# A decay recurrence on eight cores: one running product of decays in place of a table of coefficients, one transpose a block, far products over two blocks

## The chip, the cores and the metric

The kernel is one program on 8 NeuronCores of a Trainium2 chip. Each core runs the first part of the work for all 16 batches and then its own 2 batches. The metric is the device time in microseconds of the slowest core. The profile shows one execution on the slowest core, core 0.

## The reference, cut to what matters

The model is a decoder of two layers with 16 batches, 128 tokens and 128 channels. Its first layer has a wide attention, then a cross-attention step that is a recurrence over the tokens, then a gated product; its second layer has two attentions and a mixture of experts. The change touches the recurrence only. It is this, for each batch, with `W` a 128 x 128 matrix that starts as a product of the context, `x_t` the token and `lr` = 1/128:

```
for t in range(128):
    y_t = sigmoid(W @ x_t)
    W   = (1 - lr * y_t**2) * W + lr * outer(y_t, x_t)      # one decay for each output channel
```

With `a_s` = 1 - lr * y_s**2, and `d_t` the product of all `a_s` up to `t`, the argument of the sigmoid at token t is `d * (W0 x_t + lr * sum over s < t of (y_s / d_s) * (x_s . x_t))`, with `d` the product before t. Nothing but the products `x_s . x_t`, the outputs `y_s` and the decays is needed, and `W` is never built.

## The kernel before

`wide_attention` computes the first attention. `recurrence` comes next, and `own_batches` does the rest. Each of them is a set of instruction streams written by hand, one for an engine, that wait for each other by semaphores; a stage ends when all engines, SyncE (SP) with its DMA issues too, have come to its end.

`recurrence` has two stages. The first prepares: it transposes the tokens into `XTt`, builds `W0 x_t` as two parts (`W0X`), and all products `x_s . x_t` times lr in `GF`, rows by s. At its end SP writes the 15 diagonal pieces of `GF` (8 rows by 8 columns by 16 batches each) to `gstore` in HBM (L596), from where SP loads them again, spread to all partitions, as `GW` for one block at a time (L780).

The second stage is a loop over 16 blocks of C = 8 tokens (k, with j = k % 2). In a block the 8 steps are serial. Step s:

- ScalarE (ACT) takes the sigmoid of `PN` into `YC` (L900) and its square into `sq` (L905).
- VectorE (DVE) computes the next argument of the sigmoid with one scan (L965) from `YC` and `W`, a bank of PSUM that holds, for the tokens of the block still to come, their sums. It then forms the new products (`gt`, L977), decays the rows of `W` that are left (L981, output `rec_W`), decays the coefficients of the tokens done so far (L981, output `rec_YC`, growing from 16 elements to 128), and adds `gt` to `W` (L993).

`coefs` in `YC`, column 3, are these coefficients: each `y_s`, decayed by every step after it. Row 0 is the product of the decays of the block.

Between two blocks the sums for the next one are built. TensorE (PE) transposes the coefficients (L822, `ctp`), ACT copies them (L894, `cTk`), PE multiplies them by the masked products `gm` (L826, `np`), and DVE adds what came from all earlier blocks (L952, L953). The latter is `t0` (L943): the bank `rp` times row 0. `rp` holds everything in units that are not decayed. To feed it, GpSimd (POOL) divides the coefficients by row 0 (`RA`, L948, `U`, L764), PE transposes `U` (L834), ACT copies it (L910), and PE multiplies it by `gm` (L844, L868). What lies further back comes from `UT`, rows of all earlier blocks that SP has copied there (L790), times `GF` (L864): 16 products, one a batch, all in the odd slots of PE. `keep_clock` (L139) issues filler products on constant data.

GpSimd also masks the products (`gm`, L753 and L757, in even slots) and copies the 8 outputs of a block to `YT` (L768). These are the functions that the diff touches:

Of the kernel before, what the change touches and what calls it, by code (L numbers as in the profile page):

```python
# [12 lines left out]
ALU = mybir.AluOpType  # L13
# [47 lines left out]
def decoder_program(nc, a, out):  # L61
    with ExitStack() as ctx:
# [470 lines left out]
        gstore = nc.dram_tensor("gstore", (NBLK, C, B, C), F32, kind="Internal").ap()  # L533

        def recurrence(XTt, YT, more_loads):
# [3 lines left out]
             gb_ready, gb_kept, far_ready, ct_ready, ct_kept, near_ready, t0_ready, u_ready, ut_ready, ut_kept,  # L539
             p_ready, pr_ready, y_ready, yt_ready, sq_ready, gt_ready, q_ready, fin_ready, ra_ready, zero_ready, next_ready,  # L540
             c_loaded) = [s_(w) for w in (
                 "far_gram_ready far_gram_kept rp_ready rpb_ready gram_ready gram_kept masked_ready prod_ready "
                 "gb_ready gb_kept far_ready ct_ready ct_kept near_ready t0_ready u_ready ut_ready ut_kept "
                 "p_ready pr_ready y_ready yt_ready sq_ready gt_ready q_ready fin_ready ra_ready zero_ready next_ready "
# [11 lines left out]
            with ExitStack() as scope:  # L556
# [8 lines left out]
                GF = lsb("GF", [P, B, S + 2 * C])  # L565
                UT = lsb("UT", [P, B, D])
                YC = lsb("YC", [P, 2, 1 + C, B, 4])
                prod = lsb("prod", [P, NG])
                GW = lsb("GW", [P, GRING, C, B, C])
                coefs = lambda j, rows: YC[:, j, rows, :, 3]  # L570
# [5 lines left out]
                with ExitStack() as inner:  # L576
# [11 lines left out]
                    def _(sp):  # L588
# [6 lines left out]
                        for k in range(1, NBLK):  # L595
                            sp.dma_start(gstore[k], GF[C * k:C * k + C, :, C * k:C * k + C]).then_inc(g_stored[k > GFIRST], 16)  # L596

                    @block.gpsimd
                    def _(pool):
# [5 lines left out]
                        nc.gpsimd.memset(coefs(1, 0), 1.0)  # L605
                        nc.gpsimd.memset(YC[:, :, 1:, :, 0], 0.0)
                        nc.gpsimd.memset(YC[:, :, 1:, :, 1], -LR)
# [4 lines left out]
                        nc.gpsimd.memset(GF[:, :, S:S + 2 * C], 0.0)  # L612
# [73 lines left out]
                    def _(dve):  # L686
# [37 lines left out]
                cTk = lsb("cTk", [P, 2, D])  # L724
                uTk = lsb("uTk", [P, 2, D])
                PN = lsb("PN", [P, B, 4])
                t0 = lsb("t0", [P, C, B])
                sq = lsb("sq", [P, 2, B])
                gt = lsb("gt", [P, 2, C - 2, B])
                RA = lsb("RA", [P, B])  # L730
                U = lsb("U", [P, C, B])
                rp = lps("rp", [P, B, 2 * C])
                np_ = lps("np", [P, C, B])
                ctp, utp = lps("ctp", [P, D]), lps("utp", [P, D])
# [11 lines left out]
                def _(pool):  # L746
                    def slot(k, j):
# [12 lines left out]
                        if k < NBLK - 2:  # L760

                            pool.wait_ge(ra_ready, k + 1)
                            need(pool, ut_ready, k)
# [4 lines left out]
                        nc.gpsimd.tensor_copy(YT[:, C * k:C * k + C, :], fresh(j, slice(1, 1 + C))).then_inc(yt_ready, 1)  # L768
# [4 lines left out]
                def _(sp):  # L773
                    def window(k):

                        sp.wait_ge(g_stored[k > GFIRST], 16 * (GFIRST if k <= GFIRST else NBLK - 1 - GFIRST))
                        if k > GRING:
                            sp.wait_ge(gt_ready, (C - 2) * (k - GRING + 1))
                            sp.wait_ge(next_ready, k - GRING + 1)
                        sp.dma_start(GW[:, k % GRING].rearrange("p s b t -> p (s b t)"),  # L780
                                     gstore[k].rearrange("s b t -> (s b t)").unsqueeze(0).to_broadcast([P, C * B * C])
# [16 lines left out]
                def _(pe):  # L798
# [16 lines left out]
                    def slot(k, j):  # L815
# [11 lines left out]
                        if j == 0:  # L827
                            grams(k, 0)
# [945 lines left out]
```

## Time and profile before

| what | us |
|---|---|
| median of 3 runs | 574.99 (574.62 to 575.08) |
| the profiled execution | 576.22 |
| its span on core 0, the slowest | 574.4 |
| spans of the other seven cores | 567.6 to 572.3 |

The span is from the first to the last instruction, and the profiled execution is 1.8 us longer. The stages of the span: wide attention to about 234 us, preparation of the recurrence to 253.4, a stretch in which only DMAs are issued to 264.8, the 16 blocks to 430, own batches to the end. All times below are in microseconds from the start of the span unless marked ns.

### The profile page before, as it was taken

To read this page: it belongs to the slowest core of one execution; us is meant where nothing else is said; L and a number is where in the kernel's file an instruction comes from. 1 tells how busy PE (TensorE), PEld (TensorE's weight loads), DVE (VectorE), ACT (ScalarE), POOL (GpSimd) and SP (SyncE) were. 2 spreads that over 40 slices of the span, in tenths; PEclk is the share of its full clock that TensorE was granted. 3 is DMA by queue.
4 is the path that set the end of the run, shared out by engine and by line. 5 is a ranking of instruction groups with operands and counts; after the bars stand their busy time and mean duration, and the time that the engine had idled before them with its cause. 6 is when DMAs were issued, how large, how long until landed. Compare 5 with 4: busy or idle time off the path is not lost. (4 is left out here: it accounts for less than half of the span.)

```text
span 574.4 us, 9762 instructions; the slowest of 8 cores (567.6 to 574.4 us)
## 1 busy us (share of the span) xinstructions
PE 473.6 (82%) x2481; PEld 371.5 (65%) x2481; DVE 417.0 (73%) x1838; ACT 366.3 (64%) x1248; POOL 144.5 (25%) x181
## 2 busy tenths in 40 slices
PE   6999999999999999752367867977948369898996
PEld 3777888888888887541155765875844236655894
DVE  1699888999999997533777777777777785353665
ACT  2699999999999999412444344444444527383762
POOL 0244334434433334311111111112103562000000
PEclk8899999999999999976577576566588768897899
DMA  8770000000000000433012112113000000000000
GB/s 167 202 223 1 1 1 2 1 2 0 2 1 1 2 2 1 115 130 112 5 43 84 42 42 84 45 39 120 1 0 2 0 1 1 0 2 1 0 2 10
DMA packets 10919, 21.39 MB, mean 37 GB/s; under 512 B 4428, under 2 KB 7184, under 8 KB 10096
## 3 DMA queue, kind: packets, MB, share of 16 engines
q1 hardware_dynamic: 10784, 20.25, 12.4%
q10 hardware_dynamic: 80, 0.52, 0.4%
q8 instruction: 20, 0.33, 0.2%
q14 instruction: 35, 0.29, 0.2%
HBM read 19.79 MB, written 0.19 MB: 35 GB/s over the span
## 5 line engine op out<-in xcount | busy, mean ns | idle before, releaser
L394 ACT ACTIVATE a_P<-a_E,a_least 128x128 f32<-128x128 f32 x256 | 100.0, 396 | 0.0
L241 POOL TENSOR_TENSOR a_P<-a_P,a_rl 128x512 f32<-128x512 f32 x64 | 66.6, 1040 | 122.7 <-DVE a_rl L485 122.7
L900 ACT ACTIVATE rec_YC<-rec_PN 128x32 f32<-128x32 f32 x128 | 29.8, 233 | 60.0 <-DVE rec_PN L965 40.9
L492 DVE CUSTOM_DVE_ANT_0 a_E<-a_sp,causal 128x128 f32<-128x128 f32 x256 | 58.0, 283 | 0.2 <-PE a_sp L146 0.2
L444 DVE TENSOR_TENSOR a_ZL<-a_zp,a_ZH 128x512 fp32r<-128x512 f32 x57 | 39.5, 692 | 18.5 <-ACT a_ZH L380 16.6
L394 ACT ACTIVATION_READ_ACCUMULATOR a_P<-a_E,a_least 128x1 f32 x256 | 49.3, 193 | 0.0
L511 DVE TENSOR_TENSOR a_PTL<-a_tp,a_PTH 128x512 fp32r<-128x512 f32 x64 | 43.6, 682 | 3.2 <-ACT a_PTH L420 3.0
L523 DVE TENSOR_TENSOR a_OL<-a_op,a_OH 128x512 fp32r<-128x512 f32 x64 | 43.6, 682 | 1.0 <-ACT a_OH L426 1.0
L981 DVE SCALAR_TENSOR_TENSOR rec_YC<-rec_sq,rec_YC 128x16 f32<-128x16 f32 (+7 forms) x128 | 39.7, 310 | 5.8 <-ACT rec_sq L905 5.8
L965 DVE TENSOR_TENSOR_SCAN rec_PN<-rec_YC,rec_W 128x64 f32<-128x64 f32 x112 | 32.2, 287 | 14.1 <-ACT rec_YC L900 3.3
L864 PEld LDWEIGHTS rec_rp<-rec_GF,rec_UT 128*128 128x128 f32 x192 | 42.3, 334 | 0.0
L426 ACT CAST a_OH<-a_op 128x512 fp32r<-128x512 f32 x64 | 37.7, 590 | 6.1 <-PE a_op L146 3.1
L864 PE MATMUL rec_rp<-rec_GF,rec_UT 128*128 128x16 f32 x192 | 41.2, 365 | 0.0
L329 PE MATMUL a_tp<-ident,a_P 128*128 128x128 f32 x256 | 38.5, 272 | 0.7 <-POOL a_P L241 0.7
L822 PE MATMUL rec_ctp<-ident,rec_YC 128*128 128x128 f32 x15 | 7.3, 484 | 37.5 <-DVE rec_YC L981 37.4
L420 ACT CAST a_PTH<-a_tp 128x512 fp32r<-128x512 f32 x64 | 37.8, 591 | 0.3 <-PE a_tp L329 0.3
L329 PEld LDWEIGHTS a_tp<-ident,a_P 128*128 128x128 f32 x256 | 31.7, 141 | 9.2 <-POOL a_P L241 1.5
L380 ACT CAST a_ZH<-a_zp 128x512 fp32r<-128x512 f32 x57 | 33.4, 586 | 2.3 <-PE a_zp L146 2.3
L764 POOL TENSOR_TENSOR rec_U<-rec_YC,rec_RA 128x128 f32<-128x128 f32 x14 | 7.1, 504 | 101.5 <-DVE rec_RA L948 101.5
L905 ACT ACTIVATE rec_sq<-rec_YC 128x16 f32<-128x16 f32 x128 | 29.4, 230 | 4.1
L822 PEld LDWEIGHTS rec_ctp<-ident,rec_YC 128*128 128x128 f32 x15 | 3.0, 199 | 44.4 <-DVE rec_YC L981 44.4
L144 PE MATMUL a_op<-a_PTH,a_XSH 128*128 128x512 f32 x64 | 30.8, 481 | 0.3 <-DVE a_PTL L511 0.2
(326 smaller groups left out, 1338.8 us busy)
## 6 DMA issues: line engine op xcount, KB each, us to landing
rec_GW<-gstore SPq DMA_DIRECT2D x15, 512.0 KB, 3.7
DWT<-in_dwT SPq DMA_DIRECT2D x1, 1664.0 KB, 9.8
GP<-in_gpT SPq DMA_DIRECT2D x1, 1664.0 KB, 9.7
UP<-in_upT SPq DMA_DIRECT2D x1, 1664.0 KB, 13.2
CTXT<-in_ctxT SPq DMA_DIRECT2D x1, 1024.0 KB, 7.4
XT<-in_xT SPq DMA_DIRECT2D x1, 768.0 KB, 9.8
rec_UT<-rec_uTk SPq DMA_DIRECT2D x12, 64.0 KB
CTXT<-in_wk ACTq DMA_DIRECT2D x1, 512.0 KB, 5.7
```

The lines of the kernel that those rows point to most:

```text
L241: nc.gpsimd.tensor_tensor(Pb[:, n % 3], Pb[:, n % 3], rl[:, n % 2, :].unsqueeze(2).to_broadcast([P, HU, S]), ALU.mult).then_inc(pn_ready, 1)
L329: ins = nc.tensor.transpose(tp[n % 2][:, h, :], Pb[:, n % 3, h, :], ident[:])
L380: nc.scalar.copy(ZH[:, m // 4 % 2, m % 4], z_bank(m)[:]).then_inc(zh_ready, 1)
L394: ins = nc.scalar.activation(Pb[:, n % 3, h, :], Eb[:, n % 2, h, :], ACT.Exp, scale=-1.0, bias=least[:, n % 2, h:h + 1], accum_out=total[: ...
L420: nc.scalar.copy(PTH[:, n % 2], tp[n % 2][:]).then_inc(pth_ready, 1)
L426: nc.scalar.copy(OH[:, n // 4 % 2, :, n % 4, :], op[n % 2][:]).then_inc(oh_ready, 1)
L444: nc.vector.tensor_tensor(ZL[:, m // 4 % 2, m % 4], z_bank(m)[:], ZH[:, m // 4 % 2, m % 4].bitcast(F32), ALU.subtract).then_inc(zl_ready, 1)
L492: ins = nc.vector.tensor_tensor_reduce(Eb[:, n % 2, h, :], sp[n % 2][:, h, :], nmask[:], 1.0, MOST, ALU.add, ALU.min, accum_out=least[:, n ...
L511: nc.vector.tensor_tensor(PTL[:, n % 2], tp[n % 2][:], PTH[:, n % 2].bitcast(F32), ALU.subtract).then_inc(ptl_ready, 1)
L523: nc.vector.tensor_tensor(OL[:, n // 4 % 2, :, n % 4, :], op[n % 2][:], OH[:, n // 4 % 2, :, n % 4, :].bitcast(F32), ALU.subtract).then_in ...
L864: ins = nc.tensor.matmul(rp[:, b, :], UT[:, b, :], GF[:, b, bass.ds(C * k + C, 2 * C)], start=False, stop=False, skip_group_check=True)
L981: decay = lambda to, src, m: nc.vector.scalar_tensor_tensor(to, square.to_broadcast([P, m, B]), 1.0, src, ALU.subtract, ALU.mult, reverse0 ...
```

## The change

Of each block only the outputs `y_s` and one running product of decays, `DC`, are kept; the product isn't reset between blocks. The coefficients of the block are then all `y_s / DC_s`, which is `U`. So the transpose `ctp`, its copy, the product `np`, the sum `t0` and the reciprocal of row 0 are gone. `U` is made on DVE now, in two parts: the reciprocals of 6 rows after the scan of step 6, that of 2 rows after the last decay, and a product with `y` for each. All sums of a block stand in one bank, `rp[w % 2]` (two banks, one for each pair of blocks w), and are scaled by `DC` of the last step when DVE reads them. The far products are issued for a pair of blocks, 8 batches in each slot. There are 10 fillers in even slots and 30 in odd ones where 40 stood in even ones. `GF` and `GW` have the batch as their innermost index.

```diff
-                GF = lsb("GF", [P, B, S + 2 * C])
+                GF = lsb("GF", [P, S + 2 * C, B])
-                            sp.dma_start(gstore[k], GF[C * k:C * k + C, :, C * k:C * k + C]).then_inc(g_stored[k > GFIRST], 16)
+                            sp.dma_start(gstore[k], GF[C * k:C * k + C, C * k:C * k + C, :]).then_inc(g_stored[k > GFIRST], 16)
-                            nc.vector.tensor_scalar(GF[:, four(q), 0:S], fgp[q][:], LR, None, ALU.mult).then_inc(far_gram_kept, 1)
+                            nc.vector.tensor_scalar(GF[:, 0:S, four(q)].rearrange("p t b -> p b t"), fgp[q][:], LR, None, ALU.mult).then_inc(far_gram_kept, 1)
...
# PE
+                    def from_block(k, w, halves, parts):
+                        return nc.tensor.matmul(rp[w % 2][:, :, C * halves.start:C * halves.stop], uTk[:, k % 2, :],
+                                                gm[k % 2][:, parts, :].rearrange("p h (t b) -> p b (h t)", b=B),
+                                                start=False, stop=True, skip_group_check=True)
+                    def far(k, w, batches):
+                        for half_ in ut_landed:
+                            pe.wait_ge(half_, 8 * k)
+                        for b in batches:
+                            ins = nc.tensor.matmul(rp[w % 2][:, b, :], UT[:, b, :], GF[:, 2 * C * w:2 * C * w + 2 * C, b],
+                                                   start=False, stop=False, skip_group_check=True)
                     def slot(k, j):
-                            pe.wait_ge(fin_ready, C * k)
-                            nc.tensor.transpose(ctp[:], coefs(1 - j, slice(1, 1 + C)).rearrange("p s b -> p (s b)"),
-                            nc.tensor.matmul(np_[:], cTk[:, 1 - j, :], gm[1 - j][:, 0, :], start=True, stop=True).then_inc(near_ready, 1)
+                            pe.wait_ge(u_ready, k)
                             nc.tensor.transpose(utp[:], U[:].rearrange("p s b -> p (s b)"), ident[:]).then_inc(ut_ready, 1)
+                            from_block(k - 1, w, slice(j, j + 1), slice(0, 1)).then_inc(near_ready, 1)
...
# DVE, between two blocks
-                            nc.vector.tensor_tensor(t0[:], rp[:, :, C * j:C * j + C].rearrange("p b t -> p t b"),
-                                                    coefs(1 - j, slice(0, 1)).to_broadcast([P, C, B]), ALU.mult).then_inc(t0_ready, 1)
-                                nc.vector.reciprocal(RA[:], coefs(1 - j, 0)).then_inc(ra_ready, 1)
-                            nc.vector.tensor_tensor(PN[:, :, 3], np_[:, 0, :], t0[:, 0, :], ALU.add).then_inc(p_ready, 1)
-                            nc.vector.tensor_tensor(both(1), twice(np_[:, 1:C, :]), twice(t0[:, 1:C, :]), ALU.add).then_inc(pr_ready, 1)
+                            nc.vector.tensor_tensor(PN[:, :, 3], sums[:, 0, :], decayed, ALU.mult).then_inc(p_ready, 1)
+                            nc.vector.tensor_tensor(both(1), twice(sums[:, 1:C, :]),
+                                                    twice(decayed.unsqueeze(1).to_broadcast([P, C - 1, B])), ALU.mult).then_inc(pr_ready, 1)
# DVE, in step s
+                            if s == C - 2 and k < NBLK - 1:
+                                reciprocals(slice(0, C - 2))
                             dve.wait_ge(sq_ready, C * k + s + 1)
-                                decay(coefs(j, slice(0, s + 1)), coefs(j, slice(0, s + 1)), s + 1).then_inc(fin_ready, 1)
+                            before = DC[:, j, s - 1:s, :] if s else DC[:, 1 - j, C - 1:C, :]
+                            nc.vector.scalar_tensor_tensor(DC[:, j, s:s + 1, :], square, 1.0, before,
+                                                           ALU.subtract, ALU.mult, reverse0=True).then_inc(d_ready, 1)
+                            if s == C - 2 and k < NBLK - 1:
+                                scaled(slice(0, C - 2), 1)
+                            if s == C - 1 and k < NBLK - 1:
+                                reciprocals(slice(C - 2, C))
+                                scaled(slice(C - 2, C), 2).then_inc(u_ready, 1)
# POOL
-                            nc.gpsimd.tensor_tensor(U[:], coefs(j, slice(1, 1 + C)), RA[:].unsqueeze(1).to_broadcast([P, C, B]),
-                                                    ALU.mult).then_inc(u_ready, 1)
```

On DVE, from the scan of step 6 to the first scan of the next block, before (the scan is printed as SCALAR_TENSOR_TENSOR rec_PN):

```order
L965 SCALAR_TENSOR_TENSOR rec_PN<-rec_YC,rec_W 128x64
L981 SCALAR_TENSOR_TENSOR rec_YC<-rec_sq,rec_YC 128x112
L981 SCALAR_TENSOR_TENSOR rec_YC<-rec_sq,rec_YC 128x128
L943 TENSOR_TENSOR rec_t<-rec_rp,rec_YC 128x128
L948 RECIPROCAL rec_RA<-rec_YC 128x16
L952 TENSOR_TENSOR rec_PN<-rec_np,rec_t 128x16
L953 TENSOR_TENSOR rec_W<-rec_np,rec_t 128x112x2
```

and the same place now:

```order
L948 SCALAR_TENSOR_TENSOR rec_PN<-rec_YC,rec_W 128x64
L930 RECIPROCAL rec_RA<-rec_DC 128x96
L971 SCALAR_TENSOR_TENSOR rec_DC<-rec_sq,rec_DC 128x16
L936 TENSOR_TENSOR rec_U<-rec_YC,rec_RA 128x96
L971 SCALAR_TENSOR_TENSOR rec_DC<-rec_sq,rec_DC 128x16
L930 RECIPROCAL rec_RA<-rec_DC 128x32
L936 TENSOR_TENSOR rec_U<-rec_YC,rec_RA 128x32
L923 TENSOR_TENSOR rec_PN<-rec_rp,rec_DC 128x16
L924 TENSOR_TENSOR rec_W<-rec_rp,rec_DC 128x112x2
```

Five instructions ahead of the transpose of PE (from the last scan on) stand where two stood, and two behind it where four stood.

On PE, an odd slot and the even slot behind it in the middle of the loop, before:

```order
L822 MATMUL rec_ctp<-ident,rec_YC 128x128
L826 MATMUL rec_np<-rec_gm,rec_cTk 128x128
L810 MATMUL rec_rp<-rec_W0XH,rec_identR 128x256
L811 MATMUL rec_rp<-rec_W0XL,rec_identR 128x256
L864 MATMUL rec_rp<-rec_GF,rec_UT 128x16 x2
L834 MATMUL rec_utp<-ident,rec_U 128x128
L864 MATMUL rec_rp<-rec_GF,rec_UT 128x16 x14
L868 MATMUL rec_rp<-rec_gm,rec_uTk 128x256
...
L803 MATMUL rec_gp<-XTt 128x384
L834 MATMUL rec_utp<-ident,rec_U 128x128
L803 MATMUL rec_gp<-XTt 128x256
L844 MATMUL rec_rp<-rec_gm,rec_uTk 128x16x8
L139 MATMUL rec_ctp<-still 128x128 x40
```

and an odd slot with the even one behind it now:

```order
L827 MATMUL rec_utp<-ident,rec_U 128x128
L806 MATMUL rec_rp<-rec_gm,rec_uTk 128x16x8
L806 MATMUL rec_rp<-rec_gm,rec_uTk 128x256
L815 MATMUL rec_rp<-rec_GF,rec_UT 128x16 x8
L139 MATMUL rec_fill<-still 128x128 x30
...
L793 MATMUL rec_gp<-XTt 128x384
L793 MATMUL rec_gp<-XTt 128x256
L806 MATMUL rec_rp<-rec_gm,rec_uTk 128x16x8
L801 MATMUL rec_rp<-rec_W0XH,rec_identR 128x256
L802 MATMUL rec_rp<-rec_W0XL,rec_identR 128x256
L139 MATMUL rec_fill<-still 128x128 x10
L815 MATMUL rec_rp<-rec_GF,rec_UT 128x16 x8
```

Each slot has one transpose now, the far products are split between the two, and fillers end the odd slot. On SP the 15 stores of the diagonal pieces have another shape. Before:

```order
L591 DMA GP<-in_gpT 128x3328
L591 DMA UP<-in_upT 128x3328
L596 DMA gstore<-rec_GF 128x1x8 x15
L780 DMA rec_GW<-gstore 128x1024 x3
L790 DMA rec_UT<-rec_uTk 8x16x128 x2
```

and now:

```order
L591 DMA GP<-in_gpT 128x3328
L591 DMA UP<-in_upT 128x3328
L596 DMA gstore<-rec_GF 8x128 x15
L770 DMA rec_GW<-gstore 128x1024 x3
L780 DMA rec_UT<-rec_uTk 8x16x128 x2
```

A store was 128 runs of 8 elements in three dimensions and is 8 rows of 128 elements in two.

## Rows read from the trace of the kernel before

**Rows 1.** Busy time of each engine, the stretch before the blocks

```profile
253.40:264.80 11.40, 0.00 (x0) 0.00 (x0) 0.00 (x0) 0.00 (x0) 0.00 (x0) 0.58 0.08 5
```

**Rows 2.** SP's DMA issues by time: start, duration, instruction

```profile
236.30 0.33 SPq L589 DMA_DIRECT2D rec_same<-in_same  x1
253.40 10.63 SPq L596 DMA_DIRECT2D gstore<-rec_GF  x15
```

**Rows 3.** ACT copies of one size, output in order and with stride

```profile
L679 ACT COPY XT<-ln_tp 128x512 f32<-128x512 f32 x4 | 2.4, 604 | 4.6 <-PE ln_tp L649 4.6
L680 ACT COPY XTt<-ln_tp 128x512 f32<-128x512 f32 x4 | 4.2, 1041 | 0.0
```

**Rows 4.** Who waited for whom in the blocks: us in total, times, longest

```profile
ACT rec_YC L900 <- DVE rec_PN L965: 40.9, 83, 1.0
DVE rec_PN L965 <- ACT rec_YC L900: 3.3, 8, 1.9
```

**Rows 5.** Timeline between blocks 8 and 9: start, duration, engine, instruction

```profile
357.07 0.34 DVE L981 SCALAR_TENSOR_TENSOR rec_YC<-rec_sq,rec_YC 128x112 f32<-128x112 f32 x1
...
357.77 0.38 DVE L981 SCALAR_TENSOR_TENSOR rec_YC<-rec_sq,rec_YC 128x128 f32<-128x128 f32 x1 [0.37 <-ACT rec_sq L905]
...
358.21 0.49 PE L822 MATMUL rec_ctp<-ident,rec_YC 128*128 128x128 f32 x1 [2.83 <-DVE rec_YC L981]
...
360.02 0.19 DVE L952 TENSOR_TENSOR rec_PN<-rec_np,rec_t 128x16 f32<-128x16 f32 x1 [1.29 <-PE rec_np L826]
360.12 0.39 DVE L953 TENSOR_TENSOR rec_W<-rec_np,rec_t 128x224 f32<-128x224 f32 x1
...
360.60 0.29 DVE L965 TENSOR_TENSOR_SCAN rec_PN<-rec_YC,rec_W 128x64 f32<-128x64 f32 x1
```

**Rows 6.** DVE groups by shape: busy us, mean ns of one

```profile
L981 DVE SCALAR_TENSOR_TENSOR rec_YC<-rec_sq,rec_YC 128x96 f32<-128x96 f32 x16 | 5.2, 324 | 0.0
L981 DVE SCALAR_TENSOR_TENSOR rec_YC<-rec_sq,rec_YC 128x16 f32<-128x16 f32 x16 | 2.9, 183 | 0.0
L948 DVE RECIPROCAL rec_RA<-rec_YC 128x16 f32<-128x16 f32 x14 | 3.5, 247 | 0.0
```

**Rows 7.** The reciprocal of 4 elements: ns min/median/max

```profile
L485 DVE RECIPROCAL a_rl<-a_total x64: 143/168/173, 26.8 to 226.1; 128x4 f32<-128x4 f32 x64
```

**Rows 8.** Timeline, step 5 of block 8

```profile
356.26 0.17 DVE L981 SCALAR_TENSOR_TENSOR rec_W<-rec_sq,rec_W 128x16 f32<-128x16 f32 x1
...
356.34 0.32 DVE L981 SCALAR_TENSOR_TENSOR rec_YC<-rec_sq,rec_YC 128x96 f32<-128x96 f32 x1
...
356.58 0.19 DVE L993 TENSOR_TENSOR rec_W<-rec_W,rec_gt 128x32 f32<-128x32 f32 x1
```

**Rows 9.** Timeline, DVE and POOL in steps 1 and 2 of block 8

```profile
351.89 1.00 POOL L753 TENSOR_TENSOR rec_gm<-rec_graw,rec_same 128x384 f32<-128x384 f32 x1 [2.78 <-ACT rec_graw L915]
...
352.54 0.48 DVE L977 TENSOR_TENSOR rec_gt<-rec_GW,rec_YC 128x64 f32<-128x64 f32 x1
...
352.85 0.77 POOL L757 TENSOR_TENSOR rec_gm<-rec_graw,rec_same 128x256 f32<-128x256 f32 x1
...
353.07 0.65 DVE L981 SCALAR_TENSOR_TENSOR rec_YC<-rec_sq,rec_YC 128x48 f32<-128x48 f32 x1
```

**Rows 10.** Timeline, start of block 15

```profile
420.56 0.39 PE L822 MATMUL rec_ctp<-ident,rec_YC 128*128 128x128 f32 x1 [3.26 <-DVE rec_YC L981]
...
421.99 0.19 DVE L952 TENSOR_TENSOR rec_PN<-rec_np,rec_t 128x16 f32<-128x16 f32 x1 [1.07 <-PE rec_np L826]
```

**Rows 11.** The transposes: ns min/median/max, first and last start

```profile
L822 PE MATMUL rec_ctp<-ident,rec_YC x15: 390/490/494, 275.6 to 420.6; 128*128 128x128 f32 x15
```

**Rows 12.** Busy time by stretch; the column behind POOL is the granted clock

```profile
358.20:360.00 1.80, 1.34 (x5) 1.08 (x6) 0.54 (x2) 0.27 (x1) 0.85 (x2) 0.50 0.00 0
420.50:422.00 1.50, 1.00 (x9) 0.83 (x10) 0.39 (x2) 0.27 (x1) 0.00 (x0) 1.00 0.00 0
```

**Rows 13.** The far products of an odd slot, by the page's part 5

```profile
L864 PE MATMUL rec_rp<-rec_GF,rec_UT 128*128 128x16 f32 x192 | 41.2, 365 | 0.0
```

More of the change, by code:

```diff
@@ L848, in slot @@
+                            if w + 1 < NBLK // 2:
+                                ins = w0x(w + 1)
+                                if w == 0:
+                                    ins.then_inc(far_ready, 1)
+                                else:
+                                    keep_clock(fill[:], 10, D)
+                                    far(k, w + 1, range(0, B // 2))
                             return
                         if k == NBLK - 1:
-                            keep_clock(ctp[:], 60, D)
+                            keep_clock(fill[:], 60, D)
@@ L852, in slot @@
                             return
-                        if first_pair:
-                            transpose_u()
-                        pe.wait_ge(t0_ready, k)
-                        ins = w0x(bass.ds(C * k + C, 2 * C))
-                        if not first_pair:
-                            for half_ in ut_landed:
-                                pe.wait_ge(half_, 8 * (k - 1))
-                            for b in range(B):
-                                if b == 2:
-                                    transpose_u()
-                                ins = nc.tensor.matmul(rp[:, b, :], UT[:, b, :], GF[:, b, bass.ds(C * k + C, 2 * C)],
-                                                       start=False, stop=False, skip_group_check=True)
@@ L866, in slot @@
-                        ins.then_inc(far_ready, 1)
-                        pe.wait_ge(ut_kept, k)
-                        nc.tensor.matmul(rp[:], uTk[:, 0, :], gm[0][:, 1:3, :].rearrange("p h (t b) -> p b (h t)", b=B),
-                                         start=False, stop=True, skip_group_check=True).then_inc(rp_ready, 1)
+                        from_block(k - 1, w + 1, slice(0, 2), slice(1, 3)).then_inc(rp_ready, 1)
+                        if w:
+                            far(k - 1, w + 1, range(B // 2, B)).then_inc(far_ready, 1)
@@ L891, in slot @@
                         if not first_block:
-                            act.wait_ge(ct_ready, k)
-                            nc.scalar.copy(cTk[:, 1 - j, :], ctp[:]).then_inc(ct_kept, 1)
+                            act.wait_ge(ut_ready, k)
+                            need(act, ut_landed[1 - j], min(8 * (k - 2 + j), 8 * FAR))
+                            nc.scalar.copy(uTk[:, 1 - j, :], utp[:]).then_inc(ut_kept, 1)
                         for s in range(C):
@@ L899, in slot @@
                                 need(act, yt_ready, k - 1)
[L900 removed]
+                            nc.scalar.activation(YC[:, j, s, :, 2:4], PN[:, :, 3].unsqueeze(2).to_broadcast([P, B, 2]),
                                                  ACT.Sigmoid).then_inc(y_ready, 1)
                             act.wait_ge(y_ready, C * k + s + 1)
[L904 to L910 removed]
+                            need(act, d_ready, C * k + s - 1)
+                            nc.scalar.activation(sq[:, s % 2], YC[:, j, s, :, 2], ACT.Square, scale=LR ** 0.5).then_inc(sq_ready, 1)
                             if j == 0 and s in (1, 2):
@@ new lines, in reciprocals, with scaled @@
+                        def reciprocals(rows):
+                            dve.wait_ge(d_ready, C * k + rows.stop)
+                            nc.vector.reciprocal(RA[:, rows, :], DC[:, j, rows, :]).then_inc(ra_ready, 1)
+                        def scaled(rows, halves):
+                            dve.wait_ge(ra_ready, 2 * k + halves)
+                            need(dve, ut_ready, k)
+                            return nc.vector.tensor_tensor(U[:, rows, :], fresh(j, rows), RA[:, rows, :], ALU.mult)
```

120 lines of the change are left out of this document (46 added, 74 removed).

## The prediction

> **What bounds the kernel now.** I read the stages first. In the 11.4 us ahead of the blocks no engine computes anything [rows 1]. SP's own timeline says why: the 15 stores of the diagonal pieces take 10.63 us to issue, 0.71 us each, where a plain 128 x 128 load took 0.33 [rows 2]. So this stretch is bound by SP's issues.
>
> Then the blocks, by who waited for whom. ACT waited 83 times for the scan of DVE, 40.9 us in all, while DVE waited for the sigmoid in 8 scans only, 3.3 us of which 1.9 are one wait at the start [rows 4]. Inside a block DVE is the bound: what shortens its row of instructions between two scans shortens the step.
>
> Between two blocks it is a chain over engines. In rows 5 DVE has some 0.70 us to spare between the start of the instruction behind the last scan (357.07) and the arrival of the last square (357.77). From there everything is on the path: the last decay of the coefficients, the transpose at 358.21, copy and product, DVE's first sum at 360.02, the wide sum behind it, which ends at 360.51, and the first scan at 360.60. There are 15 such passages, 10.4 us apart ((420.6 - 275.6) / 14) [rows 11]. What is added between 357.77 and 358.21, or past the 0.70 us of slack, is paid 15 times.
>
> **The change part by part.** The sum is made against the profiled execution, 576.22 us; the median of the runs is 1.23 lower.
>
> *The tail of a block, +12.8.* The transpose waits for `U` now, and `U` wants reciprocals. A reciprocal of 16 elements took 247 ns [rows 6], one of 4 elements 168 ns in the median, 143 at least and 173 at most [rows 7]. That is between 6.2 ((247 - 173) / 12) and 8.7 ns ((247 - 143) / 12) for each element more; the ordinary decay goes from 183 ns at 16 elements to 324 at 96, 1.8 ns an element. I take 7. Then 96 elements cost 0.247 + 80 x 0.007 = 0.81 us and 32 cost 0.36. On the times of rows 5: reciprocal of 96 from 357.07 to 357.88; the small decay of step 6 lies beside its end; the product of 96 elements, 0.32 like the decay of that width, from 357.93, and the next instruction starts 0.08 before its end, as in rows 8: 358.16 for the last decay, 0.39 later than before. Then 0.18 for the decay of 16 elements, 0.36, 0.21 for a product of 32 (183 ns and 16 x 1.8), and some 0.05 after each: PE starts at 359.06, not 358.21. That is 0.85 a passage, times 15. Below, with 1.8 ns an element, it is 0.39; above, with 8.7, 1.01.
>
> The Trainium skill, "VectorE: DVE Perf Modes", section "First, the fixed hardware budget", says that the reciprocal is an iterative division that repeats 8 times. With the clock on the same page (0.96 GHz) my estimate from it is 8.3 ns an element, 0.97 a passage and 1.8 us more in all; the rows allow that.
>
> *Shorter steps, -4.0.* The growing decay of coefficients becomes one of 16 elements. In step 5 the decay of `rec_W` ends at 356.43, but the sum starts at 356.58, because the decay of 96 elements stands between them [rows 8]. With 16 elements it can start at 356.48: 0.10. The steps with 80, 64 and 48 gain 1.8 ns x 16 = 0.03 less each, and the first ones nothing, since there the sum already waits for `rec_W`. With step 5 that is 0.22 to 0.27; I take 0.25, times 16 blocks. Step 6 gains nothing on the path. The last block also ends on a decay of 16 instead of 128 elements: -0.2.
>
> *Copies and products, -0.7.* The chain transpose, copy, product, first sum has the same members and widths (`U` for the coefficients), so it costs what it did, 1.81 us [rows 5]. The second transpose and its copy are gone. That copy stood on ACT between step 0's square and step 1's sigmoid; it is why 7 scans waited for ACT, (3.3 - 1.9) / 7 = 0.2 each [rows 4]. About half of that is left, since the sum ahead of it would release the scan little earlier: 7 x 0.1.
>
> *POOL beside DVE, +2.8.* In an even slot two DVE instructions are stretched until POOL's masking ends: 0.48 for 64 elements (0.27 by rows 6) and 0.65 for 48 (0.24), 0.62 together [rows 9]. Both read two tensors in SBUF. Step 1 starts its sigmoid earlier now, so POOL's 1.00 us starts up to 0.6 earlier, at about the start of step 1's `gt`, and the second, 0.77, at about the next small decay. If both are met at the start, 1.77 is lost instead of 0.62. So 0 to 1.15 a pair of blocks; I take 0.4, times 7, as a stalled DVE also delays what POOL's next instruction would meet.
>
> The Trainium skill, "SBUF — State Buffer", section "SBUF: two separate sides", has it that GpSimd and VectorE lock one port pair for a whole instruction, a two-input VectorE instruction against a GpSimd one that reads SBUF. Rows 9 agree. By this rule it also matters which comes first, and the sum by its worst case would be 5.2 us longer than mine.
>
> *The wide sum, +0.8.* It reads `rp` with a stride where `np` was in order. On ACT a strided output took 1041 ns for 512 elements against 604 [rows 3], 0.9 ns an element; for 112 that would be 0.10, and below it is nothing. I take 0.05, times 15: the first scan waits for this sum.
>
> *The clock of PE, -1.4.* At block 15 the granted clock was the upper level (1.00, 2.4 GHz), and transpose to first sum took 421.99 - 420.56 = 1.43; at block 9 it was 0.50 (1.2 GHz), and it took 1.81 [rows 5, 10, 12]. The median transpose, 490 ns, is that of the lower level [rows 11]. So a passage is worth 0.38. Fillers now end the odd slots, close to the next transpose; in the slot ahead of block 15 there are none left, so that one may be lost. Ends: +0.4 and -5.3. I take about half of the 7 even passages.
>
> *PE's queue, 0.* The far products took 41.2 / 192 = 0.215 a pass [rows 13], 6.9 us an odd slot. Halved, 3.4 us lie in each slot, behind the near product (about 1.7 after the transpose). With the other products and fillers I come to 9.5 in either slot, of more than 10. The 8 in an even slot wait for SP's copy of the block before, which is issued behind the copy on ACT, some 5 us ahead of need. If that cover is gone, each us is paid 6 times.
>
> *SP's issues, -4.9.* The stores are two-dimensional now like the load with 0.33. With the 0.05 between two, 0.38 in place of 0.71, times 15; no engine works beside them, so all of it is gained. Ends: 0 if shape doesn't matter, -4.9. The value is the nearest row's.
>
> *The write of `GF`, +0.9.* DVE writes it with stride. By the pair of rows 3, 0.44 for 512 elements, and the last two of four on the path. Ends 0 and 1.8.
>
> Sum: 12.8 - 4.0 - 0.2 - 0.7 + 2.8 + 0.8 - 1.4 - 4.9 + 0.9 = +6.1, so 582.3 for a profiled execution and 581.0 for the median. Nothing outside the recurrence moves.
>
> **The rivals.**
>
> *The reciprocal is cheap when it is long.* No row shows one over 16 elements. At 1.8 ns an element the tail costs 0.39, 6.9 us less: 574.1, not slower than before. It decides at (12.8 - 6.1) / 15 = 0.45 a passage, which is 2.8 ns an element (0.096 us of tail for each ns). Against it: both ends of rows 7 give over 6. Chance 0.17.
>
> *PE's clock stays up.* With all 14 lower passages at the upper level, -5.3 instead of -1.4: 577.1. For it: the fillers, closer to the transposes. Against it: sparse far products precede the odd transposes. Chance 0.13.
>
> *POOL meets DVE as before.* Then 578.2. It depends on a tenth of a us in the start of the masking. Chance 0.10.
>
> *The steps don't get shorter*, because the sum waits for something else than the order on DVE; then the small decay does nothing it is made for: 585.0. Rows 8 speak against it. Chance 0.07.
>
> *SP's stores cost what they did*: 585.9. Chance 0.05.
>
> **How the numbers follow.** The forecast, with its terms within their ends, has 0.48: 581.0, on its own 577 to 585. What a measurement of this kernel can tell from no change is about 0.2%, 1.15 us. The first rival spreads over both sides of the time before, and several terms may each be 1 to 2 us better: faster 0.22, within 0.2% 0.12, slower 0.66. The range leaves out 1 in 10 on each side: it reaches below the cheap reciprocal, 572.5, and above the costly one of 8.7 ns (+2.4) with stalls a little over those taken, 586.0.
>
> **What would show it.** The reciprocal of 96 elements at 0.8 and that of 32 at 0.36 us. Last square to transpose 1.3 us, where 0.44 stood. Steps 2 to 5 shorter by 0.02 to 0.10. SP's 15 stores in 5.7 us. `GF`'s writes over 1.1 us. DVE's stretched instructions in even blocks, their sum against 0.62. The transpose's 390 or 490 ns says at which clock. What would make it wrong above all: a price of the long reciprocal under 3 ns an element.

## The result, and the profile after

The changed kernel is slower: 580.26 us median of 4 runs (579.3 to 581.3) against 575.04 (574.62 to 575.97) for the kernel before in the same comparison. The ratio is 1.0089, with an interval from 1.0067 to 1.0111. Forecast were 581.0 and a range from 572.5 to 586.0. The profiled execution took 580.6 us, with a span of 578.1 on core 1, the slowest; the other spans lie between 573.3 and 577.7.

The passage between two blocks comes first, from the last scan of block 8's row to the first scan of block 9 (as in [rows 5]). This is the timeline of the kernel after: start, duration, engine, instruction.

```profile
345.74 0.29 DVE L948 TENSOR_TENSOR_SCAN rec_PN<-rec_YC,rec_W 128x64 f32<-128x64 f32 x1
345.95 0.73 DVE L930 RECIPROCAL rec_RA<-rec_DC 128x96 f32<-128x96 f32 x1
...
346.59 0.20 DVE L971 SCALAR_TENSOR_TENSOR rec_DC<-rec_sq,rec_DC 128x16 f32<-128x16 f32 x1
346.71 0.32 DVE L936 TENSOR_TENSOR rec_U<-rec_YC,rec_RA 128x96 f32<-128x96 f32 x1
346.95 0.16 DVE L971 SCALAR_TENSOR_TENSOR rec_DC<-rec_sq,rec_DC 128x16 f32<-128x16 f32 x1
347.14 0.35 DVE L930 RECIPROCAL rec_RA<-rec_DC 128x32 f32<-128x32 f32 x1
347.53 0.21 DVE L936 TENSOR_TENSOR rec_U<-rec_YC,rec_RA 128x32 f32<-128x32 f32 x1
...
347.79 0.47 PE L827 MATMUL rec_utp<-ident,rec_U 128*128 128x128 f32 x1 [1.30 <-DVE rec_U L936]
348.31 0.27 ACT L879 COPY rec_uTk<-rec_utp 128x128 f32<-128x128 f32 x1 [1.75 <-PE rec_utp L827]
...
348.72 0.77 PE L806 MATMUL rec_rp<-rec_gm,rec_uTk 128*128 128x128 f32 x2 [0.45 <-ACT rec_uTk L879]
...
349.52 0.18 DVE L923 TENSOR_TENSOR rec_PN<-rec_rp,rec_DC 128x16 f32<-128x16 f32 x1 [1.78 <-PE rec_rp L806]
349.61 0.39 DVE L924 TENSOR_TENSOR rec_W<-rec_rp,rec_DC 128x224 f32<-128x224 f32 x1
...
350.09 0.29 DVE L948 TENSOR_TENSOR_SCAN rec_PN<-rec_YC,rec_W 128x64 f32<-128x64 f32 x1
```

From the scan to the transpose DVE is busy all the time but for some 0.1 us: 347.79 - 345.74 = 2.05. Before it was 1.35: in [rows 5] the row behind the scan starts at 357.07, 0.21 after it as here, and the transpose at 358.21. That is 0.70 more. From transpose to first sum it takes 1.73 where 1.81 stood, and from there to the scan 0.57 as before.

The groups of the new instructions, by shape, in the blocks: busy us, mean ns of one, idle before.

```profile
L930 DVE RECIPROCAL rec_RA<-rec_DC 128x96 f32<-128x96 f32 x15 | 10.9, 726 | 0.0
L930 DVE RECIPROCAL rec_RA<-rec_DC 128x32 f32<-128x32 f32 x15 | 5.3, 353 | 0.5
L971 DVE SCALAR_TENSOR_TENSOR rec_DC<-rec_sq,rec_DC 128x16 f32<-128x16 f32 x128 | 25.7, 201 | 0.8 <-ACT rec_sq L890 0.6 <-issue 0.3
L960 DVE TENSOR_TENSOR rec_gt<-rec_GW,rec_YC 128x80 f32<-128x80 f32 x15 | 9.5, 635 | 0.0
L923 DVE TENSOR_TENSOR rec_PN<-rec_rp,rec_DC 128x16 f32<-128x16 f32 x15 | 2.8, 186 | 26.0 <-PE rec_rp L806 26.0
```

The 635 ns in the fourth row is a mean over two kinds of block. In odd ones such a product takes 0.28; in even ones POOL stretches it. This is the timeline of steps 1 and 2 of an even block, as in [rows 9]:

```profile
351.36 1.00 POOL L750 TENSOR_TENSOR rec_gm<-rec_graw,rec_same 128x384 f32<-128x384 f32 x1 [4.60 <-ACT rec_graw L895]
...
351.48 1.04 DVE L960 TENSOR_TENSOR rec_gt<-rec_GW,rec_YC 128x80 f32<-128x80 f32 x1
...
352.44 0.72 POOL L754 TENSOR_TENSOR rec_gm<-rec_graw,rec_same 128x256 f32<-128x256 f32 x1
352.44 0.23 DVE L967 SCALAR_TENSOR_TENSOR rec_W<-rec_sq,rec_W 128x80 f32<-128x80 f32 x1
352.58 0.60 DVE L971 SCALAR_TENSOR_TENSOR rec_DC<-rec_sq,rec_DC 128x16 f32<-128x16 f32 x1
```

Each masking is met near its start: 0.76 and 0.43 lost, where 0.62 was lost in all in [rows 9].

SP's issues by time, core 1, as in [rows 2], and then the same tile on core 1 and on core 0 (ns min/median/max):

```profile
234.99 0.33 SPq L589 DMA_DIRECT2D rec_same<-in_same  x1
...
253.83 6.77 SPq L596 DMA_DIRECT2D gstore<-rec_GF  x15
```

```profile
L596 SPq DMA_DIRECT2D gstore<-rec_GF x15: 303/420/422, 253.8 to 260.2; - x15
```

```profile
L596 SPq DMA_DIRECT2D gstore<-rec_GF x15: 289/295/304, 253.9 to 258.6; - x15
```

`GF`'s writes on DVE took 1018 ns each in the first of the next two rows, and 689 in the kernel before in the second:

```profile
L695 DVE TENSOR_SCALAR rec_GF<-rec_fgp 128x512 f32<-128x512 f32 x4 | 4.1, 1018 | 4.6 <-PE rec_fgp L639 4.6
```

```profile
L695 DVE TENSOR_SCALAR rec_GF<-rec_fgp 128x512 f32<-128x512 f32 x4 | 2.8, 689 | 3.9 <-PE rec_fgp L639 3.9
```

**Where the time went.** The two slowest cores, core 0 before and core 1 after, differ by 3.7 us of span. Up to the first store the kernel after is 0.4 later (253.83 against 253.40), the stores give back 3.9, from them to the first transpose it is 0.1 more, from the first to the fifteenth transpose 6.9 more (151.87 against 144.93), and behind that 0.1. So all of the loss lies in the blocks. Worked out from the timelines of both, the means of the four parts of a block are these (the last part, the steps, goes from the first scan of a block to its last; even: with masking; at the lower clock of PE unless it says otherwise):

| us | last scan to transpose | to first sum | to first scan | the steps, to the last scan | blocks |
|---|---|---|---|---|---|
| before, odd | 1.35 | 1.81 | 0.57 | 6.27 | 7 |
| before, even | 1.37 | 1.81 | 0.57 | 6.96 | 7 |
| after, odd | 2.06 | 1.72 | 0.57 | 5.96 | 7 |
| after, even | 2.14 | 1.73 | 0.57 | 7.10 | 4 |
| after, even, upper clock | 2.05 | 1.48 | 0.57 | 7.08 | 3 |

Over the 14 intervals: 14 x 0.70 + 0.35 (one passage, the second, is that much longer) = +10.2 for the tail, 14 x -0.09 = -1.2 for the chain behind the transpose, 3 x -0.25 = -0.8 for the clock, 7 x -0.31 = -2.2 for odd steps and 7 x 0.14 = +1.0 for even ones. That is +7.0, which accounts for the 6.9 above.

### The profile page after: what moved, and what is told of

Same layout as the page of the kernel before. It is cut to its first block and busy times, and to the rows that moved or that the text cites. A ratio compares the mean times of both kernels' runs of the same rounds, so it can differ in the third digit from the quotient of the medians.

```text
span 578.1 us, 9703 instructions; the slowest of 8 cores (573.3 to 578.1 us)
## 1 busy us (share of the span) xinstructions
PE 466.4 (81%) x2457; PEld 368.6 (64%) x2457; DVE 423.9 (73%) x1869; ACT 364.3 (63%) x1234; POOL 138.1 (24%) x167
## 5 line engine op out<-in xcount | busy, mean ns | idle before, releaser
L444 DVE TENSOR_TENSOR a_ZL<-a_zp,a_ZH 128x512 fp32r<-128x512 f32 x57 | 39.4, 692 | 17.7 <-ACT a_ZH L380 15.9
L827 PE MATMUL rec_utp<-ident,rec_U 128*128 128x128 f32 x15 | 6.7, 446 | 53.8 <-DVE rec_U L936 53.8
L827 PEld LDWEIGHTS rec_utp<-ident,rec_U 128*128 128x128 f32 x15 | 2.6, 174 | 56.5 <-DVE rec_U L936 56.5
L815 PEld LDWEIGHTS rec_rp<-rec_GF,rec_UT 128*128 128x128 f32 x192 | 33.7, 267 | 1.9 <-issue 0.6
L139 PE MATMUL rec_fill<-still 128*128 128x128 bf16 x330 | 34.7, 297 | 0.0
L758 POOL COPY YT<-rec_YC 128x128 f32<-128x128 f32 x16 | 6.4, 401 | 116.0 <-ACT rec_YC L885 116.0
L139 PEld LDWEIGHTS rec_fill<-still 128*128 128x128 bf16 x330 | 33.1, 144 | 0.9 <-issue 0.3
L815 PE MATMUL rec_rp<-rec_GF,rec_UT 128*128 128x16 f32 x192 | 32.7, 316 | 0.4 <-DMA rec_UT<-rec_uTk 0.4
```

The lines of the kernel that those rows point to most:

```text
L139: nc.tensor.matmul(bank_ap, still[:, 0:P], still[:, 0:columns], start=True, stop=True)
L444: nc.vector.tensor_tensor(ZL[:, m // 4 % 2, m % 4], z_bank(m)[:], ZH[:, m // 4 % 2, m % 4].bitcast(F32), ALU.subtract).then_inc(zl_ready, 1)
L815: ins = nc.tensor.matmul(rp[w % 2][:, b, :], UT[:, b, :], GF[:, 2 * C * w:2 * C * w + 2 * C, b], start=False, stop=False, skip_group_check ...
```

## The experiments

Theory: the reciprocals in the tail cost some 10 us, POOL's stalls 3 to 4, the narrow decay gives 4 back, and the layout of `GF` 3 to 4. The rivals: the tail is paid for something else than the reciprocals (waits, the products); the layout gives nothing outside of this kernel; the stalls are part of any POOL work; PE's clock, or its queue, is what the new order of products costs. Each run was timed beside the kernel before, which took 575.43 us beside the first four and 575.26 beside the last four. The kernel after was timed beside one of 575.04, so a difference to the kernel after carries up to 0.4 us of this. The blocks' time is that from the first to the fifteenth transpose, over all eight cores.

**`layout_only`**: the kernel before with `GF` and `GW` innermost by batch, and nothing else.

```diff
-        sp.dma_start(gstore[k], GF[C * k:C * k + C, :, C * k:C * k + C]).then_inc(g_stored[k > GFIRST], 16)
+        sp.dma_start(gstore[k], GF[C * k:C * k + C, C * k:C * k + C, :]).then_inc(g_stored[k > GFIRST], 16)
...
-        nc.vector.tensor_scalar(GF[:, four(q), 0:S], fgp[q][:], LR, None, ALU.mult).then_inc(far_gram_kept, 1)
+        nc.vector.tensor_scalar(GF[:, 0:S, four(q)].rearrange("p t b -> p b t"), fgp[q][:], LR, None, ALU.mult).then_inc(far_gram_kept, 1)
```

> The kernel before with the new layout of GF, GW and gstore alone; the blocks are as before. The prediction's two terms are -4.9 for SP's issues and +0.9 for DVE's strided write, -4.0 together: 571.0 against 575.0. The two traces say less: on the slowest core the 15 stores took 6.77 us in place of 10.63 (-3.9), and the stretch from the load of rec_same to the first store was 18.2 us in the mean of the eight cores where it had been 15.9 (+2.4): -1.5, 573.5. If the 2.4 are chance between executions, 572 or less.

Measured: 571.7 us (571.0 to 572.49), ratio 0.9938 (0.9914 to 0.9962), 3.7 us less. The blocks took 142.7 to 144.8, as before (142.6 to 144.9). So the layout alone gains, and all of it ahead of the blocks. It lies nearer to the first expectation, 571.0, than to the second, 573.5. The stores took 5.03 us on even cores and 6.78 on odd ones, as in the kernel after; see below for `GF`'s write.

**`narrow_decay`**: the kernel before, but steps 1 to 5 decay only row 0 of the coefficients. The other rows miss these decays, which leaves that part of the computation out.

```diff
-            decay(coefs(j, slice(0, s + 1)), coefs(j, slice(0, s + 1)), s + 1).then_inc(fin_ready, 1)
+            m = 1 if s < C - 2 else s + 1
+            decay(coefs(j, slice(0, m)), coefs(j, slice(0, m)), m).then_inc(fin_ready, 1)
```

> The kernel before with the decay of the coefficients in steps 1 to 5 on row 0 alone, 16 elements in place of 32 to 96; the other rows are left undecayed in these steps, so the sums of later blocks are other numbers. Theory: the width of this instruction stands between the decay of rec_W and the sum, and 0.26 us a block are gained (0.10 in step 5, less in the others): 16 x 0.26 = 4.2 us, 570.8. Rival: the sum waits for something else and the steps stay as they are: 575.

Measured: 571.91 us, ratio 0.9942 (0.9922 to 0.9963), 3.5 us less. The steps of an odd block took 5.93 in the median where 6.18 is the median before (the table's 6.27 is a mean, with one block of 6.54 in it), those of an even one 6.65 for 6.94, with the transposed coefficients' copy on ACT still in its place. That is 0.25 to 0.29, the predicted 0.25. The kernel after has 5.93 too, so what else it takes out of ACT's row in step 1 gave nothing.

**`no_recip`**: the kernel after without its reciprocals; `U` is `y` times `DC`, in place of `y / DC`.

```diff
-        return nc.vector.tensor_tensor(U[:, rows, :], fresh(j, rows), RA[:, rows, :], ALU.mult)
+        return nc.vector.tensor_tensor(U[:, rows, :], fresh(j, rows), DC[:, j, rows, :], ALU.mult)
...
-        if s == C - 2 and k < NBLK - 1:
-            reciprocals(slice(0, C - 2))
...
-            reciprocals(slice(C - 2, C))
```

> The changed kernel without its two reciprocals a block: U is y times DC, not y divided by DC, so its numbers are others. Theory: the tail of a block is long because of the reciprocals. From the scan of step 6 on 0.20 us later the product of 96 elements starts, the last decay waits for its square again (0.70 after that), and the transpose follows 0.46 later, 1.16 in all where 1.84 stood: 15 x 0.68 = 10.2 us less than the changed kernel, 570.0. Rival: the added products and waits on DVE make the tail, with the reciprocals beside the wait for the square: 3 to 5 us less, 576.

Measured: 571.26 us, ratio 0.9923 (0.9895 to 0.9952), 9.0 less than the kernel after. The blocks took 142.0 to 143.2, against 151.45 to 151.98. Last scan to transpose fell from 2.05 to 1.38, 0.67 a passage and 10.1 for 15, almost back to 1.35; the other parts stayed. Against that, all transposes of the slowest core were at the lower clock, which takes 0.25 back for each of the 2 to 4 that had been at the upper one:

```profile
L827 PE MATMUL rec_utp<-ident,rec_U x15: 473/475/476, 271.5 to 414.7; 128*128 128x128 f32 x15
```

So it is the reciprocals, not the two products nor the waits between them. The two together last 1.08 us and cost 0.67. Part of the first lies where DVE would otherwise wait for the last square: in this run it waits 0.31 for it.

```profile
342.09 0.17 DVE L969 SCALAR_TENSOR_TENSOR rec_DC<-rec_sq,rec_DC 128x16 f32<-128x16 f32 x1 [0.31 <-ACT rec_sq L890]
```

**`no_mask`**: the kernel after, with POOL's masking cut to one column from the second pair of blocks on; the sums of the blocks miss most of their products.

```diff
+        wide = CB if k == 0 else 1
-        nc.gpsimd.tensor_tensor(gm[0][:], graw[0][:], same[:].unsqueeze(1).to_broadcast([P, 3, CB]),
+        nc.gpsimd.tensor_tensor(gm[0][:, 0:3, 0:wide], graw[0][:, 0:3, 0:wide], same[:, 0:wide].unsqueeze(1).to_broadcast([P, 3, wide]),
...
```

> The changed kernel with POOL's two masking instructions cut to one column a part from the second pair of blocks on (the masks of the first pair stay in use, so later sums are other numbers). Theory: each of the 7 later even blocks loses 1.19 us because two DVE instructions with two inputs in SBUF stand still until POOL's end: 8.3 us less than the changed kernel, 572. In the trace gt with 80 elements is back from 1.04 to 0.28 us and the small decay behind it from 0.60 to 0.17. Rival: the even blocks are longer for what else stands in them (square and copies on ACT, products on PE): less than 3 us.

Measured: 573.44 us, ratio 0.9965 (0.995 to 0.998), 6.8 less than the kernel after, where 8.3 had been expected. The steps of an even block fell from 7.08 to 5.93 in the median and are as long as those of an odd one. In the kernel before they exceeded the odd ones by 6.94 - 6.18 = 0.76; now it was 1.15. That the 0.76 too are POOL's is shown by `layout_mask` below, where even and odd steps both took 6.18. So the change adds 0.39 a pair by POOL, 2.7 us in all. The instructions that had been stretched are back at 282 and 177 ns in the mean:

```profile
L961 DVE TENSOR_TENSOR rec_gt<-rec_GW,rec_YC 128x80 f32<-128x80 f32 x15 | 4.2, 282 | 0.0
L972 DVE SCALAR_TENSOR_TENSOR rec_DC<-rec_sq,rec_DC 128x16 f32<-128x16 f32 x128 | 22.7, 177 | 0.8 <-ACT rec_sq L891 0.5 <-issue 0.2
```

**`mask_moved`**: the kernel after with the full masking, started behind `U`, while DVE waits for PE; one masking in each passage between blocks. PE's products for it and ACT's copy are a slot earlier.

```diff
-        pool.wait_ge(gram_kept, k + 1)
-        need(pool, rp_ready, k // 2)
-        nc.gpsimd.tensor_tensor(gm[0][:], graw[0][:], same[:].unsqueeze(1).to_broadcast([P, 3, CB]),
...
+    def mask(m):
+        i, n = m % 2, 3 - m % 2
+        pool.wait_ge(gram_kept, m + 1)
+        need(pool, (rp_ready, rpb_ready)[i], m // 2 + i)
+        nc.gpsimd.tensor_tensor(gm[i][:], graw[i][:], same[:].unsqueeze(1).to_broadcast([P, n, CB]),
...
+    if k < NBLK - 1:
+        need(pool, u_ready, k)
+        mask(k)
```

> The changed kernel with POOL's masking moved: each of the two instructions starts when U is done, so that it lies beside the transpose, copy and product between two blocks, where DVE waits 1.73 us, and not beside DVE's steps. The products that it masks are made and copied one slot earlier. Theory: the stall of 1.19 us in each of 7 even blocks is gone, as in the run with the masks cut down, which was 6.8 us faster than the changed kernel, and part of the one in block 0: 573.0. Rival: the masking of 1.00 us delays the passage itself (its product waits for the mask): 1 us more in each of 14 passages than that, 580 or above.

Measured: 572.76 us, ratio 0.995 (0.9933 to 0.9966), 7.5 less than the kernel after. Even steps took 5.93, as without masking. The timeline shows why the same work costs nothing in this place:

```profile
345.45 0.21 DVE L939 TENSOR_TENSOR rec_U<-rec_YC,rec_RA 128x32 f32<-128x32 f32 x1
...
345.74 0.99 POOL L749 TENSOR_TENSOR rec_gm<-rec_graw,rec_same 128x384 f32<-128x384 f32 x1 [1.06 <-DVE rec_U L939]
...
347.44 0.18 DVE L926 TENSOR_TENSOR rec_PN<-rec_rp,rec_DC 128x16 f32<-128x16 f32 x1 [1.78 <-PE rec_rp L805]
```

POOL is done at 346.73, and DVE has nothing to do until 347.44.

**`layout_mask`**: the kernel before with the two parts that paid, the layout and the masking in the passage, and without the rest of the change. The code is that of `layout_only` and `mask` above, but for the slots: behind `U` of slot k POOL calls `mask(k + 1)`, as the kernel before needs the masked products in another slot.

> The kernel before with the new layout of GF, GW and gstore and with the masking moved behind the making of U, into the passage between two blocks; nothing else of the change. By the sum of parts: 571.7 with the layout, less 0.62 in each of 7 even blocks and 0.4 in block 0: 567.0. Rival: POOL makes U first and masks behind it, 1.5 us in a passage in which DVE waits 1.8, so gt of step 0 meets it still: 570.

Measured: 566.92 us (565.97 to 569.41), ratio 0.9845 (0.9827 to 0.9863). It beats both kernels, by 8.3 and 13.3 us. The blocks took 138.0 to 138.6. Between it and `mask_moved` lie 5.8 us, and both have layout and masking alike: this is what the rest of the change costs, the running product with its single transpose and the new order on PE. Its parts are 0.70 x 15 and 0.35 once, less 0.25 x 16 for the shorter steps and 0.09 x 15 for the shorter chain, which makes 5.5. PE's clock adds to that, and the sum leaves it out: here 4 to 7 transposes of a core were at the upper level, in `mask_moved` 0 to 5, none on its slowest core.

**`more_fill`**: the kernel after with 30 fillers more, behind the far products of the even slots, ahead of the odd transposes, which were all at the lower clock.

```diff
                                     far(k, w + 1, range(0, B // 2))
+                keep_clock(fill[:], 30, D)
```

> The changed kernel with 30 more fillers behind the far products of each even slot, where PE is idle for 4.7 us ahead of the next transpose. Theory: then most odd transposes find the upper clock too, and a passage with it is 0.26 to 0.38 us shorter: 6 to 7 more passages, -1.6 to -2.7: 578. In the trace the transposes with 0.33 us are 9 or more of 15 instead of 3 or 4. Rival: the clock falls back all the same, or the passage isn't bound by it: 580.

Measured: 581.11 us, ratio 1.0099 (1.0082 to 1.0117), no gain. The clock did rise: 4 to 9 of the 15 transposes of a core were at the upper level, where there had been 2 to 4. On core 1, which had 9, the median is that of the upper level:

```profile
L827 PE MATMUL rec_utp<-ident,rec_U x15: 327/329/477, 270.5 to 420.9; 128*128 128x128 f32 x15
```

Its blocks took 150.4 us, 1.5 less than core 1 of the kernel after. But each such passage gives only 0.25, and the cores had 1 to 6 more of them than in the kernel after, not 6 to 7. And on three cores, 2, 5 and 6, one transpose started 0.67 late, as PE was still at the fillers when `U` was there. This is core 2, the slowest of this run (578.3):

```profile
333.50 3.36 PE L139 MATMUL rec_fill<-still 128*128 128x128 bf16 x30
...
335.71 0.21 DVE L937 TENSOR_TENSOR rec_U<-rec_YC,rec_RA 128x32 f32<-128x32 f32 x1
336.55 0.23 PEld L827 LDWEIGHTS rec_utp<-ident,rec_U 128*128 128x128 f32 x1
336.65 0.42 PE L827 MATMUL rec_utp<-ident,rec_U 128*128 128x128 f32 x1
```

Its last scan stood at 333.92, so scan to transpose took 2.73 instead of 2.05. The time of the kernel is that of its slowest core, and blocks of cores 2, 5 and 6 took 152.0 to 152.3. The expectation of 578 missed: the passages gained were fewer and worth no more than the lower end of its 0.26 to 0.38, and the late transposes were not in it.

**`no_fill`**: the kernel after without fillers in the blocks.

```diff
-                keep_clock(fill[:], 10, D)
-    keep_clock(fill[:], 30, D)
```

> The changed kernel without the 10 and 30 fillers of the slots (the 60 of the last slot stay). Theory: all 15 transposes come at the lower clock, which costs the 3 or 4 passages that had the upper one 0.26 us each, and the far products in even slots are slower, off the path: 581 to 582. Rival: the fillers do nothing or stand in the way: 580 or less.

Measured: 582.16 us, ratio 1.0117 (1.0101 to 1.0134). No transpose of any core was at the upper level, and the blocks took 152.5 on all eight, 0.5 to 1.1 more than with the fillers of the change:

```profile
L827 PE MATMUL rec_utp<-ident,rec_U x15: 472/473/475, 270.7 to 423.2; 128*128 128x128 f32 x15
```

So the whole of the clock between none and all 15 transposes is 15 x 0.25 = 3.8 us, and the kernel has 0.5 to 1.0 of it.

## Why the prediction came out, point by point

The sign and the time came out (forecast 581.0, measured 580.26). Of the +6.1 of the sum the profiled pair shows +4.4 and the medians +5.2. Several terms missed in size, and their errors partly cancel: the tail came out 2 us under the forecast, while the clock and the stores gave 1 us less each. That the time lies within 1 us of the forecast is in part luck.

| term | predicted | measured | from |
|---|---|---|---|
| tail of a block | +12.8 | +10.5, and 0.35 once | 0.70 x 15 |
| shorter steps | -4.0 | -4.0 | 6.18 to 5.93, `narrow_decay` |
| end of the last block | -0.2 | -0.2 | last scan to the end of the blocks, 1.29 and 1.08 |
| copies and products | -0.7 | -1.3 | 1.81 to 1.72, x 15 |
| POOL beside DVE | +2.8 | +2.7 | `no_mask`, 0.39 x 7 |
| wide sum | +0.8 | 0 | 0.57 in both, 390 and 389 ns |
| clock of PE | -1.4 | -0.4 | 3 x 0.25 against 1 x 0.38 |
| PE's queue | 0 | 0 | scan to transpose 2.05 in all but one passage |
| SP's issues | -4.9 | -3.9 | odd cores; -5.6 on even ones |
| write of `GF` | +0.9 | +0.6 to +1.6 | below |

*The tail of a block.* The mechanism was right, `no_recip` shows it; the size was off. The reciprocal of 96 elements took 726 ns instead of the 0.81 us assumed, that of 32 took 353 as expected. (726 - 353) / 64 is 5.8 ns an element, just under the lower end of the bound that [rows 6, 7] gave, 6.2. The rest is in the hand-over: the product of 96 elements started at 346.71, still beside the small decay, 0.76 behind the start of the reciprocal, where I had 0.86, and from there to the transpose it took 1.08 where I had 1.13. By the Trainium skill, "VectorE: DVE Perf Modes", section "First, the fixed hardware budget", whose 8 repeats I turned into 8.3 ns an element, the tail would be 0.97; measured here were 5.8 ns and 0.70, so that estimate was too high. The first rival, a cheap long reciprocal, needed 2.8 ns and is out.

*Shorter steps.* Right in mechanism and size. In step 5 the sum starts at 345.44, 0.13 behind the start of the small decay at 345.31; before it stood 0.24 behind that of the wide one [rows 8]. These are the rows now:

```profile
345.31 0.17 DVE L971 SCALAR_TENSOR_TENSOR rec_DC<-rec_sq,rec_DC 128x16 f32<-128x16 f32 x1
345.44 0.20 DVE L976 TENSOR_TENSOR rec_W<-rec_W,rec_gt 128x32 f32<-128x32 f32 x1
```

*Copies and products.* The term was mis-sized, and for the wrong reason. The wait of ACT in step 1 gave nothing (`narrow_decay`). Instead the chain behind the transpose is 0.09 shorter: from the start of the product to the sum it is 349.52 - 348.72 = 0.80, where it was 0.87 (359.15 to 360.02).

*POOL beside DVE.* The size is right, and the way there not quite: the two stretched instructions lose 1.19 together instead of 0.62, 0.57 more, but of this 0.39 reaches the end of the block. The Trainium skill, "SBUF — State Buffer", section "SBUF: two separate sides", has a DVE instruction with two inputs in SBUF and a GpSimd one that reads SBUF lock each other out for a whole instruction. The trace agrees: DVE's product started 0.12 behind POOL's masking and ended 0.16 behind its end, at 1.04 us for an instruction of 0.28, and `mask_moved` got 7.5 us back with the same instructions in another place. I had named this as a cost, but not asked where POOL's work would cost nothing. Of what was tried it gained most without taking anything out.

*The wide sum.* 389 ns against 390: the stride of its input in PSUM cost nothing, and the price that I took from a strided output doesn't hold for a strided input.

*The clock of PE.* The count of even passages came out (half of 7 were taken, 2 to 4 of a core had the upper level, 3 on the slowest); what failed is the price, and the lost passage of block 15, which stood among the ends and not in the sum. The upper level is worth 0.25 a passage now, not 0.38. At it the product, from its start to the sum, took 421.99 - 421.39 = 0.60 before and takes 392.52 - 391.83 = 0.69 now, while at the lower level it went from 0.87 to 0.80; so the clock is worth 0.11 in this product where it was worth 0.27. The product reads `gm` with a stride now, and whether that is the reason wasn't tried. These are its rows at the upper level in the kernel after (core 1, block 12):

```profile
391.05 0.33 PE L827 MATMUL rec_utp<-ident,rec_U 128*128 128x128 f32 x1 [1.37 <-DVE rec_U L936]
391.42 0.27 ACT L879 COPY rec_uTk<-rec_utp 128x128 f32<-128x128 f32 x1 [1.60 <-PE rec_utp L827]
...
391.83 0.66 PE L806 MATMUL rec_rp<-rec_gm,rec_uTk 128*128 128x128 f32 x2 [0.45 <-ACT rec_uTk L879]
...
392.52 0.18 DVE L923 TENSOR_TENSOR rec_PN<-rec_rp,rec_DC 128x16 f32<-128x16 f32 x1 [1.53 <-PE rec_rp L806]
```

The transpose of block 15, at the upper level before [rows 10], was lost, as feared. The term also went by the slowest core: in the kernel before, 1 to 7 of the 15 transposes of a core were at the upper level, one on core 0, and this is why its blocks took 142.6 us on one core and 144.9 on others. The rival "stays up" gets no support: even 9 of 15 are worth 2.2 us, not 5.3.

*SP's issues.* What the issues became shorter was gained, as said, since nothing works beside it. But the issue of a store took 0.295 on even cores and 0.42 on odd ones, and the slowest core was an odd one. The row with 0.33 that I went by is the same on both.

*The write of `GF`.* One write is 0.33 longer (1018 and 689 ns), not 0.44. What reaches the path can't be read from one pair: from the load ahead of the preparation to the first store, different cores of one execution differ by up to 4.8 us. With the old layout 16 cores of two kernels took 13.5 to 18.3, mean 16.1; with the new one 64 cores of eight kernels took 14.3 to 18.9, mean 17.7. The shortest differ by 0.8, the longest by 0.6, the means by 1.6. What makes the cores differ wasn't tried.

## What to carry to other kernels

Before an operation is put on the path between two serial stages, price it by its slope per element and not by its shortest case: reciprocals of 96 and 32 elements stand on the path here and cost some 10 us, more than all that the steps became shorter. Then ask of what a change takes away whether it was on the path: of the two transposes with their copies and products only one was between the blocks' last square and first scan, and that one is still there. When a transfer's issues are exposed, try its shape first; the same two indices swapped in three tensors gave 3.7 us without a touch on the loop. And when two engines stretch each other's instructions, look for the place where one of them waits for a third: the same masking cost 1.15 us in a row of DVE's steps and nothing in the passage where DVE waits for PE.

## What the runs showed of the hardware

- A DMA issue on SP depends on the shape and on the core. 15 stores in three dimensions took 10.63 us on all eight cores; in two dimensions 5.03 on cores 0, 2, 4, 6 and 6.78 on cores 1, 3, 5, 7, the same in all eight kernels with this layout. The loads of `GW` show it too: 388 and 496 ns in the median on cores 0 and 1.
- A reciprocal on DVE costs 5.8 ns an element between 32 and 96, and 353 - 247 = 106 ns more from 16 to 32.
- An output with stride took DVE 1018 ns for 512 elements against 689 in order; an input with stride from PSUM took nothing more (389 and 390 ns).
- Without a transpose at the upper clock the blocks are equal to 0.1 us on all cores (152.47 to 152.58 in `no_fill`); what differs between the cores of one execution lies in that clock and ahead of the blocks.
- The fp32 product that reads its moving operand with a stride took 0.80 us at the lower and 0.69 at the upper clock from start to its reader, the one in order 0.87 and 0.60.
